# Silu written through tanh, and a shorter lead-in to two causal attentions

### Which function is being tuned?

```python
scores = jnp.einsum('bhqd,bhkd->bhqk', q, k) * scale        # both 16-head attentions
attn   = jax.nn.softmax(jnp.where(causal, -jnp.inf, scores), axis=-1)
out    = jnp.einsum('bhqk,bhkd->bhqd', attn, v) ...

xq = activation_quant(rms_norm(x))                          # feed-forward of layer 0
g  = jax.nn.silu(ternary_matmul(xq, W_g))
u  = ternary_matmul(xq, W_u)
y  = ternary_matmul(g * u, W_d)
```

### What does the change do?

In both 16-head attentions batch 0's six score pairs stand at steps 0 to 5, later batches' pairs two steps earlier than before, and the turned scores begin at step 11 instead of 13. The maxima of batch 0 are transposed at steps 3 and 6, ahead of the other background work of a step. The fillers of these steps fall from 3 per step to 2 (steps 0 to 5) and 1 (from step 6). Projections move to later steps. In the feed-forward, Silu(x) becomes (x/2)(1 + tanh(x/2)): ScalarE does Tanh and a Copy of the gate out of PSUM, VectorE one more scalar_tensor_tensor. Silu of the experts stays.

```diff
 N_E = 4
-T_LAG = 13
+T_LAG = 11
 SH = T_LAG + 2
 TAIL = SH - 2
-EARLY = (0, 3, 15, 27)
+EARLY = (0, 3, 18, 30)
 KQ, KT = 3 * HD, 3 * HD + 1
...
         fsc = sb("fsc", [P, 2])
-        finv = sb("finv", [P, 2])
+        fhalf = sb("fhalf", [P, 2])
+        fcube = sb("fcube", [P, 2])
         sg = sb("sg", [P, 2, 512])
+        gate = sb("gate", [P, 2, 512])
         pr = sb("pr", [P, 2, 512])
...
         f_silu = sem("f_gate_read")
+        f_half = sem("f_gate_times_one_plus_tanh")
         f_part = sem("f_down_part_done")
...
+        def turn_at(b, half):
+
+            return (3, 6)[half] if b == 0 else 6 * half + 5
+
         def heads_of(kind):
...
             return None
+
+        def score_pair(sub, s):
+
+            if 0 <= s < PAIRS:
+                return 0, s
+            at = pair(sub, s + 2)
+            return at if at is not None and at[0] > 0 else None
...
                         pe.wait_ge(oread.sem, oread.done(G * 8 - 1))
-                    times = 3
+                    times = 2 if s < PAIRS else 1
                 elif sub == 0 and -6 <= s < T_LAG:
...
                         pe.wait_ge(consts, 7)
-                    times = 3
+                    times = 3 if s < 0 else 2 if s < PAIRS else 1
                 elif sub == 4 and s >= 64:
...
             def background(sub, s):
+                for b, o in tasks(sub, s):
+                    for half in range(2):
+                        if o == turn_at(b, half):
+                            turn_max(sub, b, half)
                 for b, o in early(sub, s):
...
                         transpose_batch(X[:, 2 * b:2 * b + 2, :], "xT", sub, b)
-                    if o == 5:
+                    if o == 6:
                         project(sub, b, "q")
...
                 for b, o in tasks(sub, s):
-                    if o == 5:
+                    if o == 7:
                         project_values(sub, b)
                     for half in range(2):
-                        if o == 6 * half + 7:
-                            turn_max(sub, b, half)
                         if o == T_LAG + 6 * half + 9:
...
                 for s in range(start, STEPS_END[sub]):
-                    at = pair(sub, s)
+                    at = score_pair(sub, s)
                     if at is not None:
...
                         for half in range(2):
-                            if o == 6 * half - 5 and b >= 2:
+                            if o == 6 * half - 7 and b >= 2:
                                 load_stacks(sub, b, half)
...
                         ln_root(3, b)
-                    if o == 6:
+                    if o == 7:
                         low_part(qr[:, b % 2, :, 1], qf, qr[:, b % 2, :, 0], "q", sub, b)
...
                     if v >= 2:
-                        result(act, "up", (v - 2) // 4, (v - 2) % 4)
+                        act.wait_ge(f_half, v - 1)
                     act.wait_ge(f_gate, v + 1)
-                    act.activation(sg[:, k % 2, :], pS[0], ACT.Silu,
-                                   scale=finv[:, k // 2:k // 2 + 1]).then_inc(f_silu, 1)
+                    act.activation(sg[:, k % 2, :], pS[0], ACT.Tanh, scale=fhalf[:, k // 2:k // 2 + 1])
+                    act.activation(gate[:, k % 2, :], pS[0], ACT.Copy).then_inc(f_silu, 1)
                 k = f_unit(o, 40)
...
             def background(sub, s):
+                for b, o in tasks(sub, s):
+                    for half in range(2):
+                        if o == turn_at(b, half) + 2:
+                            load_max(sub, b, half)
                 for b, o in early(sub, s):
...
                 for b, o in front(sub, s):
-                    if o == 6:
+                    if o == 7:
                         queries_or_keys(sub, b, "q")
...
                     for half in range(2):
-                        if o == 6 * half + 9:
-                            load_max(sub, b, half)
                         if o == T_LAG + 6 * half + 8:
...
                         result(dve, "up", b - 1, 3)
-                    dve.tensor_scalar(finv[:, :], amax[:, :], 1.0 / 127.0, None, ALU.mult).then_inc(f_step, 1)
+                    dve.scalar_tensor_tensor(fcube[:, :], amax[:, :], 0.5 / 127.0 ** 2, amax[:, :], ALU.mult, ALU.mult)
+                    dve.tensor_scalar(fhalf[:, :], amax[:, :], 0.5 / 127.0, None, ALU.mult).then_inc(f_step, 1)
                     dve.wait_ge(f_step, at + 7)
...
                         full(dve, "prT", (v - 2) // 4, (v - 2) % 4)
+                    dve.scalar_tensor_tensor(pr[:, k % 2, :], sg[:, k % 2, :], 1.0, gate[:, k % 2, :],
+                                             ALU.add, ALU.mult).then_inc(f_half, 1)
+                    dve.wait_ge(f_half, v + 1)
                     bank, n = full(dve, "up", b, k)
-                    dve.scalar_tensor_tensor(pr[:, k % 2, :], bank[:, :], finv[:, k // 2:k // 2 + 1],
-                                             sg[:, k % 2, :], ALU.mult, ALU.mult).then_inc(gread[n], 1)
+                    dve.scalar_tensor_tensor(pr[:, k % 2, :], bank[:, :], fcube[:, k // 2:k // 2 + 1],
+                                             pr[:, k % 2, :], ALU.mult, ALU.mult).then_inc(gread[n], 1)
                 if o in (44, 48):
...
             def background(sub, s):
+                for b, o in tasks(sub, s):
+                    for half in range(2):
+                        if o == turn_at(b, half) + 1:
+                            copy_max(sub, b, half)
                 for b, o in early(sub, s):
...
                 for b, o in tasks(sub, s):
-                    if o == 6:
+                    if o == 8:
                         values(sub, b)
                     for half in range(2):
-                        if o == 6 * half + 8:
-                            copy_max(sub, b, half)
                         if o == T_LAG + 6 * half + 10:
...
                 for s in range(start, STEPS_END[sub]):
-                    at = pair(sub, s)
+                    at = score_pair(sub, s)
                     if at is not None:
...
                     background(sub, s)
```

### What does the profiler show before the change?

The page is one execution under the profiler, slowest core; times in us unless marked ns, Lnnn a source line. Parts: engine busy times, 40 slices in busy tenths (PEclk is TensorE's granted clock), DMA queues, the critical chain, the costliest instruction groups (busy, mean ns, idle before and its releaser), DMA issues. The chain is left out here.

```text
span 765.4 us, 13118 instructions
## 1 busy us (share of the span) xinstructions
PE 689.3 (90%) x4626; PEld 538.3 (70%) x4626; DVE 436.0 (57%) x951; ACT 280.3 (37%) x639; POOL 190.9 (25%) x226
## 2 busy tenths in 40 slices
PE   8789987888999999998999998889888999999992
PEld 6346664565676888887898797645555788888882
DVE  1233477668763545564555466345662377777777
ACT  4013553965615451371362252204344422222220
POOL 4011011212311431350241142230011124334421
PEclk9888998999999999999999999999998999999997
DMA  6995820001220001010020020553320001211201
GB/s 195 196 306 156 209 43 1 2 2 42 83 76 1 29 11 36 14 34 27 1 79 0 0 43 1 125 166 68 77 66 2 1 22 41 62 41 41 56 5 55
DMA packets 36750, 46.23 MB, mean 60 GB/s; under 512 B 4192, under 2 KB 28640, under 8 KB 36704
## 3 DMA queue, kind: packets, MB, share of 16 engines
q1 hardware_dynamic: 36192, 45.49, 22.1%
q10 hardware_dynamic: 512, 0.13, 0.1%
HBM read 31.78 MB, written 13.63 MB: 59 GB/s over the span
## 5 line engine op out<-in xcount | busy, mean ns | idle before, releaser
L1670 DVE TENSOR_REDUCE nmx<-pS 128x4 f32<-128x1024 f32 (+1 forms) x48 | 58.8, 1224 | 95.6 <-PE pS L537 95.6
L1380 ACT ACTIVATE pbuf<-pTO 128x1024 f32<-128x1024 f32 x48 | 49.1, 1023 | 106.6 <-PE pTO L557 106.6
L1217 POOL TENSOR_TENSOR pbuf<-pbuf,rinv 128x512 f32<-128x512 f32 x48 | 49.9, 1040 | 149.3 <-DVE rinv L1713 149.3
L1370 ACT ACTIVATE pbuf<-pS,nmax 128x128 f32<-128x128 f32 (+1 forms) x128 | 52.3, 417 | 91.7 <-DVE nmax L1707 91.5
L1223 POOL TENSOR_TENSOR rstd<-veps,mhalf 128x2 f32<-128x2 f32 x24 | 17.2, 718 | 193.7 <-DVE veps L1735 193.7
L1503 ACT ACTIVATE sg<-pS 128x512 f32<-128x512 f32 x34 | 20.3, 597 | 103.9 <-PE pTO L790 52.7
L988 PEld LDWEIGHTS pG<-wr,hid 128*128 128x128 f32 x408 | 53.3, 191 | 5.0 <-issue 2.5
L988 PE MATMUL pG<-wr,hid 128*128 128x256 f32 x408 | 54.4, 283 | 2.2 <-DVE X L2073 2.2
L2073 DVE SCALAR_TENSOR_TENSOR X<-pG,cwe,X 128x256 f32<-128x256 f32 x136 | 56.2, 476 | 0.0
L940 PE MATMUL pG<-stk,qr 128*128 128x512 f32 x192 | 51.5, 407 | 2.2 <-DVE X L1995 2.2
L790 PE MATMUL pS<-XTr,wr 128*128 128x512 f32 x204 | 53.4, 397 | 0.0
(11 more groups left out here) (206 smaller groups left out, 1446.5 us busy)
## 6 DMA issues: line engine op xcount, KB each, us to landing
stk<-qk_stacks SPq DMA_DIRECT2D x64, 192.0 KB, 4.4
wqkv<-in_wexp SPq DMA_DIRECT2D x17, 384.0 KB, 3.1
qk_stacks<-kr SPq DMA_DIRECT2D x8, 512.0 KB, 3.1
qk_stacks<-qr SPq DMA_DIRECT2D x8, 512.0 KB, 5.3
ww<-in_wwide SPq DMA_DIRECT2D x8, 512.0 KB, 3.7
qk_stacks<-kr SPq DMA_DIRECT2D x8, 256.0 KB, 2.2
qk_stacks<-qr SPq DMA_DIRECT2D x8, 256.0 KB, 3.8
X<-in_x SPq DMA_DIRECT2D x4, 256.0 KB, 2.9
```

Source lines behind the costliest of these rows:

```text
L1217: pool.tensor_tensor(v, v, rinv[:, u % N_P, 0:n].unsqueeze(2).broadcast_to(list(v.shape)), ALU.mult).then_inc(normed.sem, 1)
L1370: e = act.activation(dst[:, h, :], src[:, h, :], ACT.Exp, bias=nmax[:, u % N_P, h:h + 1], accum_out=rsum[:, u % N_P, h:h + 1])
L1380: act.activation(pexp[:, n % N_E, :, :], pTT[:, :, :], ACT.Exp).then_inc(n_exp.sem, 1)
L1670: dve.reduce_max(dst, pSS[:, :, :].rearrange("p e (h k) -> p e h k", h=4 if kind == "first" else 2), AX.X, negate=True).then_inc(n_max.sem, 1)
```

### What were the times without the change?

| what | value |
|---|---|
| time, median of 3 | 768.24 us (762.0 to 773.78) |
| the profiled execution | 767.29 us, span 765.4 us |
| TensorE (PE) busy | 689.3 us, 90% |
| VectorE (DVE) busy | 436.0 us, 57% |
| ScalarE (ACT) busy | 280.3 us, 37% |
| fillers of stages 0 and 4 (L639) | 158, mean 392 ns |
| maximum of a score pair (L1670, DVE) | 48, mean 1224 ns |
| Exp of a turned pair (L1380, ACT) | 48, mean 1023 ns |

### Did it help?

Run time went up by 2.8%.

The changed kernel took 786.24 us (median of 4 runs, 784.85 to 788.78), against 771.01 us for the kernel before measured beside it: the ratio is 1.028, with an interval of 1.019 to 1.037. Two of those four runs of the kernel before were in a slower state that its runs sometimes show, and the ratio leaves them out, so it is larger than the quotient of the two medians. The changed kernel is slower, by 15 to 28 us by this interval. The profiled execution took 786.85 us, its span is 785.0 us.

The account below looks back on a forecast made before the run. TensorE was taken to bound most of the span, partly held up or filled with fillers where the change acts. Gains of 4.5, 5.5 and 3 us sum to 13 us on the path: 755 us predicted, range 743 to 767.

Parts of the forecast that it names:

- the offsets after batch 0 are unchanged relative to each other, so nothing else should move: Both 16-head attentions, later batches: spacing stays as before, so no time change was counted beyond the three terms.
- The lead-ins: First score pair to first turned scores in both attentions: gains of 4.5 us in the first, 5.5 us in the second.
- The DMA wait of 2.4 us: End of the first attention's lead-in: the wait for the maxima's DMA should go, as the maxima leave earlier.
- the 23 forecast: First attention's lead-in: 23 us instead of 27.5, from six pairs in 14 to 17 us plus some 7 us.
- the forecast of 16.5 us: Second attention's lead-in: about 16.5 us instead of 22.2, with fewer fillers and pairs at 2.2 us.
- The named way to a slower time: Lead-ins and tail: fewer fillers halve TensorE's clock some 15 us, longer gate chain delays the tail; about 775 us; slower 0.06.
- The feed-forward term: Feed-forward: with Tanh sharing Exp's table nearly all table loads go, TensorE gains idle time; net gain 3 us.

### Why was the prediction wrong?

The forecast was 755 us, 13 us saved; the kernel took 786.24 us, 2.8% more than before.

**The step that failed first was "the offsets after batch 0 are unchanged relative to each other, so nothing else should move".** The steps of the attention kept their distances, but the order inside a step did not. On ScalarE the two DMA issues for the next batch's maxima came to stand ahead of the copy that empties the attention's PSUM bank. That is the main cause. TensorE waited 9.3 us instead of 6.3 us for this copy in the second attention, in pieces of 0.5 to 2.1 us, and behind two of them, of 1.38 us each, the clock fell to half. Between the first and the last maximum there it was 0.84 on average instead of 1.00, and the stretch took 83.6 us instead of 73.5; two further falls in it lie behind other waits. With nothing but the copy put ahead of the issues again, the changed kernel took 770.58 us, 15.7 us less, and the ratio to the kernel before fell from 1.028 to 1.006 (1.001 to 1.012). With Silu and the old number of fillers the same move took the new schedule from 783.41 to 761.04 us, the ratio from 1.022 to 0.998. The same step failed a second time at the entry to the second attention: the query projections had moved a step later, the queries of its first batch came later, and TensorE stood idle 4.09 us there, where it had not before. That wait stayed when the copy was put ahead (4.10 us), and no run took it out alone.

**Most of the cost went through the clock.** The waits for the copy grew by 2.9 us in that stretch (from 1.5 to 4.4); the stretch grew by 10.1. The same four transposes took 0.66 us at full clock and 1.12 us at the lower level, in this row of the changed kernel's timeline:

```profile
553.08 1.12 PE L605 MATMUL pG<-ident,ou 128*128 128x128 f32 x4 [1.38 <-ACT ou L1413]
```

The Trainium skill (TensorE: Matmul & The Clock Gate, "HAM oscillation — how this bites in real kernels") describes a kernel that waits 3 to 5 us for a DMA between bursts of matmuls and starts each next burst at half rate. The trace shows the same sequence behind a shorter wait: 0.50 was granted after one of 1.38 us. It does not show it behind each: a wait of 2.12 us for the same copy, at 600.49 us in the changed kernel, was followed by full clock.

**The lead-ins: mechanism half right, size wrong.** From the first score pair to the first turned scores 4.5 and 5.5 us were to be saved; 1.0 and 1.6 came, and the wait of 4.09 us ahead of the second outweighs its 1.6. The DMA wait of 2.4 us did go. In the first attention the six pairs were to take 14 to 17 us and the projections 7. The pairs took 18.1 us, as TensorE had 0.51 of its full clock from 24 to 44 us, against 0.83 before; the projections took 7.1; and the next batch's first pair, 1.3 us ahead of the first turned scores, was not in the sum. With the fillers put back the clock there was 0.79, and the whole still took 25.7 us instead of the 23 forecast. In the second attention, where nothing stood between two pairs, they followed each other at 2.1 to 2.2 us, as forecast, but three projections between and behind them, of 3.5, 1.9 and 1.1 us, were left out of the forecast of 16.5 us. The named way to a slower time, that fewer fillers let the clock fall, was a true effect and too small to decide: fewer fillers alone made the kernel before slower by a ratio of 1.006, and putting them back into the changed kernel gave some 4.5 us.

**The feed-forward term had the wrong sign.** Tanh does share a table with Exp: the thirteen loads at layer 0's Silu and Exps went, and one more behind them, and ScalarE's busy time from 140 to 160 us fell from 17.94 to 12.00 us. The Trainium skill (ScalarE: Activation LUTs, "Table sets: the hidden batching unit") lists tanh in the set of exp; the trace agrees, and a load took 1.28 us here. But a busy ScalarE was not what TensorE waited for longest. VectorE's product was, and it got one more operation of 0.68 us per unit. Tanh alone took 780.24 us (ratio 1.018, 1.005 to 1.031), with TensorE's waits for that product up from 4.9 to 10.8 us. About half of that loss arose before the second attention, where these waits grew by 5.9 us and the clock from 180 to 240 us was 0.94 instead of 0.99; the rest arose at a lower clock in code that was not changed, behind waits that the kernel before has too, and stays open.

Alone, the fewer fillers cost 0.6%, Tanh 1.8% (0.5 to 3.1) and the schedule 2.2% (0.9 to 3.6); together they cost 2.8%. They do not add, which fits a loss that they share through the clock, or the width of the intervals; neither was tested separately. Put on one after another they do give the whole: the schedule with the copy ahead, Silu and the old fillers took 761.04 us, as fast as the kernel before; Tanh and the fewer fillers brought 9.5 us more, and the issues ahead of the copy 15.7 us more.

### What carries over to other kernels?

When work is moved within a step, compare each engine's instruction order, not only the step numbers: an issue of DMAs placed ahead of a PSUM copy on the same queue delays everything behind the copy. Before work is taken off an engine that looks full, look at which engine ends the waits, and at where the replacement puts its extra operation. Where TensorE runs near full, price a new wait of 1 to 2 us with and without the matmuls behind it at half clock, as either can follow.

### What did the runs show of the hardware that was not expected?

Waits as short as 1.4 us, together with the short ones before them, were followed by 5 us or more at the lower clock level in a stretch where TensorE had seemed safe at 1.00. The length of a wait did not decide it: the same waits of 0.85 and 0.3 us in the second attention were followed by a fall to 0.51 in the kernel with Tanh alone and by full clock in the kernel before, and one of 2.12 us in the changed kernel by full clock. Two DMA issues held ScalarE's queue for 1.29 us; they began while an Exp ran, but the copy behind them in the program had to wait, and ScalarE stood idle for 1.05 us. And the place of these issues in ScalarE's program was worth 15.7 to 22.4 us over the whole kernel.
